# A graph-attention edge stage, walked in pairs of blocks instead of single blocks

**Trace summary.** The page is one execution under the profiler, slowest core; times in us unless marked ns, Lnnn a source line. Parts: engine busy times, 40 slices in busy tenths (PEclk is TensorE's granted clock), DMA queues, the critical chain, the costliest instruction groups (busy, mean ns, idle before and its releaser), DMA issues.

```text
span 2305.7 us, 60439 instructions
## 1 busy us (share of the span) xinstructions
PE 1983.5 (86%) x16541; PEld 1928.0 (84%) x16541; DVE 1664.7 (72%) x5919; ACT 1246.8 (54%) x2187; POOL 1512.2 (66%) x1891
## 2 busy tenths in 40 slices
PE   6999999999999958878888888888888888888885
PEld 6999999999999958777777777777777777777775
DVE  5888888888888847666666666666666666666664
ACT  4888888888888824333333333333333333333342
POOL 2444444444444468777777777777777777777763
PEclk9999999999999979999999999999999999999998
DMA  6999999999999955455555555555555555555541
GB/s 229 387 397 398 399 396 398 397 398 397 398 399 396 388 169 140 131 141 141 149 153 155 159 159 161 160 162 165 164 163 165 167 168 168 168 169 168 171 141 60
DMA packets 180210, 541.82 MB, mean 235 GB/s; under 512 B 59079, under 2 KB 93645, under 8 KB 180164
## 3 DMA queue, kind: packets, MB, share of 16 engines
q1 hardware_dynamic: 119620, 327.83, 39.6%
q0 software_dynamic: 60544, 213.44, 30.1%
HBM read 330.18 MB, written 237.58 MB: 246 GB/s over the span
## 4 chain that ended last, share of the span: by engine, by line
issue 26%; POOL 26%; PE 6%; DVE 3%; POOLq 2%; DVEq 0%; ACT 0%; DMA 0%; ACTq 0%
POOL edge_terms L503 11%; POOL xs L503 5%; POOL out_dram L537 5%; POOL rstd L531 3%; POOL xd L503 2%; PE psum L586 2%; PE psum L595 2%; PE psum L552 1%; DVE top L725 1%; DVE ahead L721 1%; POOLq L503 1%; PE psum L567 1%; POOLq L56 0%; DVE res L637 0%; PE psum L581 0%
## 5 line engine op out<-in xcount | busy, mean ns | idle before, releaser
L232 PE MATMUL psum<-w_node,xT 128*128 128x132 f32 x4704 | 595.6, 277 | 2.5 <-DVE res L290 2.2
L232 PEld LDWEIGHTS psum<-w_node,xT 128*128 128x128 f32 x4704 | 560.5, 191 | 3.0 <-issue 2.4
L503 POOL DMA_INDIRECT edge_terms<-attention_terms,idx x392 | 394.1, 1005 | 119.8 <-issue 109.1
L351 POOL TENSOR_SCALAR negmean<-part 128x1 f32<-128x1 f32 x392 | 199.9, 510 | 411.9 <-DVE res L290 410.7
L260 ACT ACTIVATE junk<-res,negmean 128x768 f32<-128x768 f32 x392 | 367.1, 937 | 118.9 <-POOL negmean L351 118.9
L290 DVE SCALAR_TENSOR_TENSOR res<-psum,xin 128x384 f32<-128x384 f32 x784 | 401.8, 550 | 0.0
L689 DVE TENSOR_SCALAR res<-res,negmean,rstd 128x768 f32<-128x768 f32 x201 | 139.2, 692 | 325.7 <-POOL rstd L531 325.7
L626 ACT ACTIVATE weightT<-below 12x128 f32<-12x128 f32 x201 | 62.0, 309 | 569.7 <-DVE below L730 569.7
L595 PE MATMUL psum<-w_agg,aggT 128*128 128x128 f32 x2412 | 347.4, 301 | 0.0
L552 PE MATMUL psum<-same,y 128*128 128x128 f32 x2412 | 335.7, 294 | 2.2 <-DVE y L708 2.2
L243 PE MATMUL psum<-ident,xin 128*128 128x128 f32 x2352 | 322.4, 274 | 12.3 <-DMA xin<-in_x_dram 12.3
(11 more groups left out here) (80 smaller groups left out, 2682.1 us busy)
## 6 DMA issues: line engine op xcount, KB each, us to landing
xin<-in_x_dram SPq DMA_DIRECT2D x196, 768.0 KB, 7.5
out_dram<-res SPq DMA_DIRECT2D x195, 768.0 KB, 5.1
dst_row<-in_dst_rows_dram SPq DMA_DIRECT2D x201, 64.0 KB, 3.7
edge_terms<-attention_terms,idx POOLq DMA_INDIRECT x392, 3.0
attention_terms<-terms SPq DMA_DIRECT2D x195, 24.0 KB, 6.2
apart<-apart_rows SPq DMA_DIRECT2D x201, 6.0 KB
xd<-in_x_dram,idx POOLq DMA_INDIRECT x201, 4.7
out_dram<-res,out_idx POOLq DMA_INDIRECT x201
```

What stands on the lines that cost most here:

```text
L232: last = nc.tensor.matmul(ps[:, c // 3, c % 3, :], xT[:, t % 2, c * P:(c + 1) * P], w_node[:, c, :], start=True, stop=True)
L351: nc.gpsimd.tensor_scalar(negmean[:, s, j, :], part[:, s, j, 0:1], part[:, s, j, 1:2], -1.0 / F, ALU.add, ALU.mult).then_inc(mean_ready, 1)
L503: nc.gpsimd.indirect_dma_start(out=dest, out_offset=None, in_=source, in_offset=bass.IndirectOffsetOnAxis(ap=idx[:, b.s, k:k + 1], axis=0) ...
```

**Old kernel.**

| what | value |
|---|---|
| time, median of 3 runs | 2308.14 us (2307.93 to 2312.3) |
| span of the profiled execution | 2305.7 us |
| node stage, about | 0 to 820 us |
| edge stage, about | 820 to 2306 us |
| busy in 1200 to 1600 us (400 us) | PE 321.98, DVE 267.32, ACT 155.72, POOL 318.44 |
| granted TensorE clock in 1200 to 1600 us | 0.94 |
| chain that ended last, share of the span | issue 26%, POOL 26%, PE 6%, DVE 3% |

**Task.**

```python
ft = einsum('nhd,ed->nhe', hh, W_fc)              # hh = x as [n, 12, 64]
a1, a2 = (ft * attn_l).sum(-1), (ft * attn_r).sum(-1)
e = leaky_relu(a1[src] + a2[dst], 0.2)
m = segment_max(e, dst);  ee = exp(e - m[dst])
alpha = ee / segment_sum(ee, dst)[dst]
agg = segment_sum(alpha[:, :, None] * ft[src], dst)
res = einsum('nhd,ed->nhe', hh, W_res)
out = layernorm(x + relu(res + agg))
```

**Modification.** The edge stage walks pairs of blocks. A step handles pair p and pairs ahead of and behind it; a ring of 8 block slots is 4 pair slots. The scores of the two blocks of a pair go into one tile (rows 0 to 11 and 32 to 43 after the turn), so the score transpose, both max scans, the subtraction, the exp, the two weight transposes, the equality matrix, the reciprocal and the share are issued once per pair. The scores are copied from PSUM to SBUF ahead of the scans. Work on 768 columns (weigh, sums, projections, residual, square, normalise) is still done per block, as are the four gathers and the scatter. The lookahead differs: GpSimd gathers for pair p+3 (xs: p+2) in step p and scatters pair p-2; VectorE normalises pair p-1 in step p. GpSimd's gather for pair p+3 waits for the residuals of pair p-1, which had the same slots. The core of the diff (declarations, ScalarE's and some of VectorE's small helpers are left out; their operations are those of before):

```diff
+                def __init__(self, lap, k):
+                    self.lap, self.k = lap + k // RPAIR, k % RPAIR
+                    self.p = RPAIR * self.lap + self.k
...
+                    self.blks = [Blk(self, m) for m in range(self.w)]
+                    self.slots = slice(2 * self.k, 2 * self.k + self.w)
...
+            AHEAD, BEHIND = 4, 3
...
+            NPAIR = -(-NBLK // 2)
+            at_step = {}
+            for p in range(NPAIR):
+                level = max(v for v, f in enumerate(FIRST) if f <= 2 * p)
+                start = at_step[p - 1] + 1 if p else 0
+                if level:
+                    last_j = min(2 * p + 1, NBLK - 1) - FIRST[level]
+                    start = max(start, at_step[needs(level, last_j) // 2] + 3)
+                at_step[p] = start
...
+                    nc.gpsimd.memset(apart[:], 0.0).then_inc(apart_cleared, 1)
+                    nc.gpsimd.memset(edge_terms[:], 0.0).then_inc(terms_cleared, 1)
+                    nc.gpsimd.memset(score_row[:], 0.0).then_inc(terms_cleared, 1)
+                    pool.wait_ge(terms_cleared, 2)
...
-                    def step(blk):
-                        if b := blk(5):
-                            hold(pool, idx_set, b.n + 1)
-                            hold(pool, res_set, b.n + 1 - R)
-                            gather(b, xd[:, b.s, :], x, 1, xd_in)
-                            if not b.level:
-                                gather(b, edge_terms[:, b.s, 1, :], table, 1, terms_in)
-                                gather(b, edge_terms[:, b.s, 0, :], table, 0, terms_in)
-                            else:
...
+                    def step(pair):
+                        if b := pair(3):
+                            hold(pool, idx_set, b.p + 1)
+                            hold(pool, res_set, 2 * b.p - R + 2)
+                            for e in b.blks:
+                                gather(e, xd[:, e.s, :], x, 1, xd_in)
+                            for e in b.blks:
+                                if not b.level:
+                                    gather(e, edge_terms[:, e.s, 1, :], table, 1, terms_in)
+                                    gather(e, edge_terms[:, e.s, 0, :], table, 0, terms_in)
+                                else:
+                                    take(e)
+                        if (b := pair(2)) and not b.level:
+                            for e in b.blks:
+                                gather(e, xs[:, e.s, :], x, 0, xs_in)
+                        if b := pair(-1):
+                            hold(pool, var_set, b.p + 1)
+                            nc.gpsimd.tensor_tensor(rstd2[:, b.slots, 0], var2[:, b.slots, 0],
+                                                    half[:].to_broadcast([P, b.w]), ALU.pow).then_inc(rstd_set, 1)
+                        if b := pair(-2):
+                            hold(pool, out_idx_set, b.p + 1)
+                            for e in b.blks:
+                                hold(pool, norm_set, e.n + 1)
+
+                                nc.gpsimd.indirect_dma_start(
+                                    out=out, out_offset=bass.IndirectOffsetOnAxis(ap=out_idx[:, e.s:e.s + 1], axis=0),
+                                    in_=res2[:, e.s, :], in_offset=None,
+                                    bounds_check=N - 1, oob_is_err=False).then_inc(out_done[e.s], 16)
...
+                    def step(pair):
+                        now, soon, later = pair(), pair(1), pair(2)
+                        a, b = (now.blks + [None])[:2] if now else (None, None)
+                        la, lb = (later.blks + [None])[:2] if later else (None, None)
+                        if a:
+                            sum_by_node(a)
+                        if la:
+                            turn(la)
+                        if a:
+                            project_node(a)
+                            project_sums(a)
+                        if soon:
+                            wait(pe, alpha_set, soon.p)
+                            wait(pe, den_set, soon.p)
+                            hold(pe, exp_done, soon.p + 1)
+                            hold(pe, below_set, soon.p + 1)
+                            nc.tensor.transpose(wm_ps[:, 0, :, :].rearrange("p m h -> p (m h)")[:, 0:M2],
+                                                weightT[:, soon.i, :], ident[0:M2, 0:M2])
+                            nc.tensor.transpose(wm_ps[:, 1, :, :].rearrange("p m h -> p (m h)")[:, 0:M2],
+                                                top[:, soon.i, :], ident[0:M2, 0:M2]).then_inc(wm_done, 1)
+                        if b:
+                            sum_by_node(b)
+                        if soon:
+                            pe.wait_ge(wm_set, soon.p + 1)
+                            pe.wait_ge(same_set, soon.p + 1)
+                            for e in soon.blks:
+                                last = nc.tensor.matmul(den_ps[:, e.m, :], same[:, e.s, :], wmd[:, soon.k, 0, e.m, :],
+                                                        start=True, stop=True)
+                            last.then_inc(den_done, 1)
+                        if lb:
+                            turn(lb)
+                        if b:
+                            project_node(b)
+                        if later:
+                            score_pair(later)
+                        if b:
+                            project_sums(b)
                     walk(pe, step)
 
...
+                    def add_up(b):
+                        dve.wait_ge(proj_done, b.n + 1)
+                        wait(dve, out_done[b.s], b.uses - 16)
+                        nc.vector.scalar_tensor_tensor(out=res2[:, b.s, :], in0=proj, scalar=0.0, in1=xd[:, b.s, :],
+                                                       op0=ALU.max, op1=ALU.add, accum_out=part2[:, b.s, :]
+                                                       ).then_inc(res_set, 1)
...
+                    def soft_top(b):
+                        dve.wait_ge(score_done, b.p + 1)
+                        wait(dve, score_set, b.p - 1)
+                        nc.vector.tensor_copy(score[:, b.i, :], score_ps[0:M2, :]).then_inc(score_set, 1)
+                        dve.wait_ge(score_set, b.p + 1)
+                        dve.wait_ge(apart_in[b.k], 32 * b.lap + 16 * b.w)
+                        wait(dve, top_set, b.p - 1)
+                        nc.vector.tensor_tensor_scan(ahead[:, b.i, :], apart[:, b.k, 0:P], score[:, b.i, :],
+                                                     LOWEST, ALU.add, ALU.max).then_inc(ahead_set, 1)
+                        dve.wait_ge(ahead_set, b.p + 1)
+                        wait(dve, wm_done, b.p - 1)
+                        nc.vector.tensor_tensor_scan(top[:, b.i, ::-1], apart[:, b.k, P:0:-1], ahead[:, b.i, ::-1],
+                                                     LOWEST, ALU.add, ALU.max).then_inc(top_set, 1)
+                        dve.wait_ge(top_set, b.p + 1)
...
+                    def share(b):
+                        dve.wait_ge(den_done, b.p + 1)
+                        wait(dve, alpha_set, b.p - 1)
+                        nc.vector.reciprocal(rden[:, b.i, 0:b.w, :], den_ps[:, 0:b.w, :]).then_inc(rden_set, 1)
...
+                    def finish(b):
+                        dve.wait_ge(ssq_set, b.blks[-1].n + 1)
+                        nc.vector.tensor_scalar(var2[:, b.slots, 0], ssq2[:, b.slots, 0], 1.0 / F, EPS,
+                                                ALU.mult, ALU.add).then_inc(var_set, 1)
+
+                    def normalise(b):
+                        dve.wait_ge(rstd_set, b.p + 1)
+                        for e in b.blks:
+                            nc.vector.tensor_scalar(res2[:, e.s, :], res2[:, e.s, :], negmean2[:, e.s, :],
+                                                    rstd2[:, e.s, :], ALU.add, ALU.mult).then_inc(norm_set, 1)
+
+                    def step(pair):
+                        now, soon, later, before = pair(), pair(1), pair(2), pair(-1)
+                        if before and before.w > 1:
+                            add_up(before.blks[1])
+                        if soon:
+                            soft_top(soon)
+                        if now and now.w > 1:
+                            weigh(now.blks[1])
+                        if now:
+                            add_up(now.blks[0])
+                        if before:
+                            finish(before)
+                        if soon:
+                            take_weights(soon)
+                        if later:
+                            score_rows(later)
+                            match(later)
+                        if b := pair(4):
+                            nc.vector.tensor_copy(idx[:, b.slots, :], all_cols[:, b.pick(), :]).then_inc(idx_set, 1)
+                        if before:
+                            nc.vector.tensor_copy(out_idx[:, before.slots], all_cols[:, before.pick(), 2]
```

(180 more changed lines are left out.)

288 lines of the change are left out of this document (65 added, 223 removed).

**Predicted.** The prediction took GpSimd's queue of indirect transfers to bound the edge stage. It added 12 us for the end and nothing for the loop to 2308 us, giving 2320 us, range 2285 to 2368.

**After the run.** The kernel now needs 1.4% more time.

The changed kernel took 2343.34 us (median of 4 runs, 2340.59 to 2344.54) against 2309.30 us before beside it (2307.93 to 2312.30): a ratio of 1.0144, 95% interval 1.0128 to 1.0159. It is slower by 34 us. Its profiled execution spans 2340.6 us (before: 2305.7).

The account below looks back on a forecast made before the run.

Parts of the forecast that it names:

- GpSimd bounds the edge stage: Edge stage, 1200 to 2200 us: GpSimd's queue 797 us busy, 204 us idle, nearly all issue; 14.5 us a pair.
- so the steady stage keeps about 14.5 us a pair: Steady edge stage: ten indirect transfers and one rstd per pair stay, nothing removed lies on the path, so no change.
- its way to a faster kernel: GpSimd's long transfers: fewer small VectorE operations shorten them, some 0.15 us a block, ending near 2285 us; faster given 0.25.
- The loop through the residual: GpSimd's step p after pair p-1's residual: 13.8 us plus four handoffs against 14.5, a tie; nothing counted.
- The end: After the last row gather: about eleven blocks left instead of nine, at 6.2 us each, about 12 us more.
- the empty steps: Between the levels: longer with pairs, but said to carry little; no size given.

**Why the prediction was right about the direction and wrong about the size.**

The prediction said 2320 us, 12 us slower than the 2308 us it started from; 2343 us was measured, 34 us slower than the kernel before beside it.

- The prediction said that GpSimd bounds the edge stage, in both kernels. That held: in the steady stretch its queue of indirect transfers has next to no idle time but its own issue gaps of 0.30 us, and the work saved on VectorE and TensorE shortened nothing.
- It said that GpSimd's ten transfers and one rstd (its one small operation) per pair stay, that nothing removed lies on the path, "so the steady stage keeps about 14.5 us a pair." This is the step that failed: longer transfers were put at nothing. From one rstd to the next the mean went from 14.47 to 14.69 us, 20 us over 93 pairs, of which 15 us are the same transfers taking longer and 5 us are gaps. An indirect transfer that GpSimd starts while VectorE runs an operation with both operands in SBUF is held until that operation ends: it took 1.30 us in the mean under the weighing of the source rows (xs times alpha), against 1.00 us under the residual, which has one operand in PSUM. The pairs fix a new order between the two queues, in which the weighing falls upon 137 transfers instead of 96 and the second scan on 72 instead of 30; normalise, which holds transfers as well, falls on fewer, 98 instead of 135, but holds them longer. What all transfers took over 1 us each grew from 77.4 to 95.2 us. These 17.8 us are the main cause of the loss, about half of it by the traces.
- The runs bear this out. Two more multiplications of xs by alpha a pair, in idle time of VectorE, cost the changed kernel 64 us with both operands in SBUF against the same with one in PSUM, which cost nothing (2406.2 and 2342.2 us). With alpha kept in PSUM in both kernels, after which the weighing holds no transfers, GpSimd's busy time up to the last gather of source rows differed by 2.0 us between the two kernels instead of 19.6, and the times, 2280.3 and 2301.1 us, by 21 us instead of 34. A swap of two VectorE steps in the changed kernel, with the same operations, took it to 2327.1 us, also 21 us above the kernel before beside it.
- The rows that the prediction rested on showed it: the same operation, an indirect transfer of 128 rows, with means from 1005 to 1261 ns. It read the long ones as something that fewer VectorE operations would shorten, and used that only for its way to a faster kernel. What matters is which operations they are and when they run.
- The loop through the residual (GpSimd's next gathers wait for it, behind rstd and normalise), put at 13.8 us against 14.5 and counted as nothing, did not bind in the steady stage: there GpSimd waited for next to nothing but issue. At the start of the stage it did, with one wait of 3.1 us and one of 0.9; the gaps grew by 6.5 us in all.
- The end was put at 12 us more, as two more blocks of TensorE work after the last gather of source rows, and the empty steps were said to carry little. The size was near (80.0 to 89.0 us), the reason was not: 431 matmuls ran after that gather instead of 420, a quarter of a block, while TensorE's gaps of over 1 us in it grew from 5.2 to 15.6 us. So the empty steps between the levels, now of pairs, carry most of it. That is read from the traces; no run undid it. As the forecast of a slower kernel rested on this term alone, its right direction was in part luck.

The windows from the last gather of source rows on (stretch, length, busy us of PE, PEld, DVE, ACT and POOL with their instructions, granted clock, DMA share, GB/s) show that end, first of the kernel before, then of the kernel after:

```profile
2225.70:2265.70 40.00, 35.74 (x306) 33.60 (x306) 28.76 (x101) 19.38 (x33) 15.47 (x17) 1.00 0.31 98
2265.70:2289.00 23.30, 16.43 (x118) 15.42 (x117) 11.01 (x37) 7.07 (x12) 10.81 (x11) 0.78 0.23 91
...
2251.60:2291.60 40.00, 34.69 (x302) 33.18 (x301) 24.08 (x71) 18.56 (x31) 16.07 (x17) 1.00 0.26 93
2291.60:2325.00 33.40, 20.15 (x131) 18.71 (x131) 12.59 (x40) 7.38 (x13) 9.39 (x10) 0.74 0.14 47
```

For 40 us TensorE is nearly full in both (35.74 and 34.69 us). Nearly all of its remaining work then takes 23 us in the kernel before, of which it is busy for 16, and 33 us in the kernel after, of which it is busy for 20; in the rest it waits in the steps between the levels.

**What to carry to other kernels.**

Where GpSimd issues indirect transfers and bounds a stage, count as its cost also every VectorE operation with both operands in SBUF that can fall upon the start of a transfer, and any other that is seen to hold transfers, as normalise did here; look for transfers of the same kind with unlike lengths, and see what VectorE did when the long ones began. Putting one small operand (alpha) into PSUM took 42 us from the changed kernel and 26 to 29 us from the kernel before, at about the same length of the operation. Work that was taken from engines with idle time gained nothing here, and the coarser step cost at both ends of the stage: 6.5 us of gaps, most of them at its start, and 9 us at its end.

**What the runs showed of the hardware that was not expected.**

- A held transfer ends a nearly fixed time after the VectorE operation: 0.84 to 0.91 us after y (the weighing) in the traces of the kernel before and the kernel after, where one that is not held takes 1.00 us in all.
- Whichever comes first has its way, and the line between them is sharp. In these two traces, transfers that began up to 0.044 us into y were not held (0.99 to 1.04 us), and two that began 0.045 and 0.046 us into it took 1.78 and 1.79 us. Where a transfer began in the first 0.044 us of y, y itself took up to 1.03 us instead of 0.96. So a transfer that comes first holds y for less than 0.1 us, and not for its whole length as the Trainium skill, "SBUF — State Buffer", section "Who interferes with whom", has it; here the measurement decides.
- Normalise has one tensor operand, in SBUF, and holds transfers too: 98 transfers of the kernel after, all of them the scatter behind rstd, began under it and took 1.43 us in the mean, ending some 0.92 us after it. That is read from the traces; no run moved normalise. Two normalise operations ran from 1611.36 to 1612.62 there, and the scatter that had begun at 1611.51 ended at 1612.95, 0.92 us after the first: it got in between the two.
- The same section of the Trainium skill tells of a probe in which tensor_copy seemed to stall a DMA and tensor_tensor did not. Here tensor_tensor with both operands in SBUF does hold up indirect transfers, by 64 us over the kernel when 1.8 us of it a pair were added: the section's rule on two SBUF inputs holds for them, and the probe's finding does not carry over.
